# Where in a step TensorE multiplies the previous step's probabilities with the values

### What is the reference?

```python
scores = jnp.einsum('bhqd,bhkd->bhqk', q, k) / jnp.sqrt(jnp.asarray(HD, x.dtype))
causal = jnp.tril(jnp.ones((n, n), dtype=bool))
scores = jnp.where(causal, scores, jnp.asarray(-jnp.inf, scores.dtype))
probs = jax.nn.softmax(scores, axis=-1)
out = jnp.einsum('bhqk,bhkd->bhqd', probs, v)
out = out.transpose(0, 2, 1, 3).reshape(b, n, D)
return out @ Wo.T + bo
...
x = x + attention(layernorm(x)) + experts(layernorm(x))   # once for each layer
```

### What was edited?

The call of `attend` for the previous step's unit moves from behind the four pairs of maxima and scores to between the second pair and the third. What had followed it or stood before it keeps its order otherwise; no other engine's program changes.

```diff
@@ -1230,6 +1230,8 @@
                 if tile_turned(g):
                     turn_tokens(*tile_turned(g))
                 for j in range(GH):
+                    if j == 2 and unit(g - 1):
+                        attend(*unit(g - 1))
                     for piece in work[j:j + 1]:
                         maxima(*piece)
                     if j == 2:
@@ -1251,8 +1253,6 @@
                     turn_set(q, n)
                 for n, q in at_step(g, TURN):
                     turn_maxima(q, n)
-                if unit(g - 1):
-                    attend(*unit(g - 1))
                 for c, q in at_step(g, OT):
                     turn_output(q, c)
                 for _, q in at_step(g, [GATE_ROWS]):
```

### What did one profiled run look like?

One profiled execution on the slowest core, in us unless ns is written; L12 is line 12 of the kernel. 1 busy time (PEld: TensorE's weight loads), 2 busy tenths in 40 slices (PEclk: granted clock), 3 DMA queues, 4 the chain that ended last, 5 costly groups with the idle time before them and its releaser, 6 DMA issues.

```text
span 3206.0 us, 61821 instructions
## 1 busy us (share of the span) xinstructions
PE 3023.8 (94%) x19056; PEld 1584.5 (49%) x19056; DVE 2361.0 (74%) x7245; ACT 1980.2 (62%) x4954; POOL 1022.9 (32%) x1244
## 2 busy tenths in 40 slices
PE   5899999999999999999999999999999999999998
PEld 3454544445455554544446455454545545544443
DVE  5676768777786776878777687777878768787774
ACT  2466656566666666666666666666666666666665
POOL 4115134151422414334151341513324142241512
PEclk7999999999999999999999999999999999999999
DMA  6767455363554645446374564635547365453642
GB/s 188 206 164 219 125 155 151 105 199 114 179 180 147 181 128 164 138 132 180 105 217 131 162 179 126 194 93 161 164 131 217 120 183 153 146 163 95 185 132 76
DMA packets 328101, 496.01 MB, mean 155 GB/s; under 512 B 56832, under 2 KB 242656, under 8 KB 327776
## 3 DMA queue, kind: packets, MB, share of 16 engines
q1 hardware_dynamic: 293536, 416.99, 44.0%
q0 software_dynamic: 24576, 67.14, 6.8%
q10 hardware_dynamic: 9664, 7.93, 0.9%
HBM read 344.19 MB, written 152.84 MB: 155 GB/s over the span
## 4 chain that ended last, share of the span: by engine, by line
PE 80%; DVE 9%; issue 4%; ACT 3%; DMA 2%; SPq 1%; POOL 0%; another core or an unknown queue 0%; DVEq 0%; ACTq 0%; POOLq 0%
PE po L1137 16%; PE pmx L1087 15%; PE pst L1074 14%; PE pst L1121 10%; PE pmx L1207 6%; PE pst L1106 5%; PE pst L1218 4%; PE pmx L1176 4%; PE pst L1095 3%; DVE pmx L836 3%; PE pst L1143 2%; PE pmx L1155 2%; ACT probs L679 1%; DVE x L968 1%; DMA xg<-x_slots 1%
## 5 line engine op out<-in xcount | busy, mean ns | idle before, releaser
L679 ACT ACTIVATE probs<-pst 128x512 f32<-128x512 f32 (+3 forms) x3072 | 1406.3, 496 | 466.5 <-PE pst L1074 435.3
L590 POOL TENSOR_SCALAR_AFFINE_SELECT probs<-probs 128x512 f32<-128x512 f32 x512 | 325.8, 636 | 1820.7 <-ACT probs L679 1818.1
L832 DVE TENSOR_REDUCE rmax<-pmx 128x1 f32<-128x512 f32 x1024 | 669.2, 683 | 141.9 <-PE pmx L1087 133.5
L1074 PE MATMUL pst<-qs,k_first 98*128 98x512 bf16 (+3 forms) x2048 | 693.6, 344 | 42.8 <-issue 21.3
L836 DVE CUSTOM_DVE_ANT_0 pmx<-pmx,mask,rmax 128x128 f32<-128x128 f32 (+3 forms) x1024 | 538.8, 556 | 245.6 <-PE pmx L1087 203.2
L1087 PE MATMUL pmx<-k_first,qs 96*128 96x512 bf16 (+2 forms) x2048 | 671.3, 345 | 20.8 <-DVE rmax L836 5.7
L1137 PE MATMUL po<-probs,v 128*32 128x512 f32 (+3 forms) x6144 | 665.4, 505 | 4.5 <-POOL probs L590 4.5
L836 DVE CUSTOM_DVE_ANT_0 pmx<-pmx,mask 128x128 f32<-128x128 f32 (+3 forms) x1024 | 483.5, 510 | 178.0 <-PE pmx L1087 144.8
L1087 PEld LDWEIGHTS pmx<-k_first,qs 96*128 96x128 bf16 x2048 | 199.5, 99 | 366.7 <-issue 159.7
L1087 PE MATMUL pmx<-k_second,qs 96*128 96x128 bf16 (+3 forms) x1024 | 306.6, 304 | 27.9 <-DVE otok L948 14.1
L1074 PE MATMUL pst<-qs,k_second 98*128 98x512 bf16 (+3 forms) x1024 | 304.3, 303 | 14.6 <-ACT probs L679 11.1
(11 more groups left out here) (121 smaller groups left out, 3356.5 us busy)
## 6 DMA issues: line engine op xcount, KB each, us to landing
wt<-w_tiles SPq DMA_DIRECT2D x161, 513.0 KB
qk_parts<-parts SPq DMA_DIRECT2D x256, 192.0 KB
xg<-x_slots SPq DMA_DIRECT2D x368, 128.0 KB
y_slots<-ys SPq DMA_DIRECT2D x368, 128.0 KB
wt<-w_tiles SPq DMA_DIRECT2D x184, 256.0 KB
qs<-qk_parts SPq DMA_DIRECT2D x128, 192.0 KB
qs<-qk_parts SPq DMA_DIRECT2D x128, 128.0 KB
k_first<-qk_parts SPq DMA_DIRECT2D x64, 192.0 KB, 2.9
```

What stands on the lines that cost most here:

```text
L590: pool.affine_select(out=tri, in_=tri, compare_op=ALU.is_ge, fill=0.0, base=0, pattern=[[0, GH], [1, P]], channel_multiplier=-1).then_inc( ...
L679: act.activation(probs[:, u % 2, j, 0:w], ps[:, 0:w], ACT.Exp, scale=DH ** -0.5).then_inc(st_read, 1)
L832: dve.tensor_reduce(rmax0[:, col:col + 1], src, AX_X, ALU.max).then_inc(mx_read, 1)
L1074: pe.matmul(ps[:, 0:w], keys[0:SROWS, j, k % HT * P:(k % HT + 1) * P], qs[0:SROWS, set_no(q, n) % QRING, j, a:a + w], start=True, stop=Tru ...
```

### What were the times without the change?

| | before |
|---|---|
| time, median of 3 runs | 3202.75 us (3201.89 to 3211.81) |
| profiled execution, own time | 3207.84 us |
| its span | 3206.0 us |
| granted TensorE clock, mean | 0.978 of full speed |
| TensorE (PE) busy | 3023.8 us, 94% |
| VectorE (DVE) busy | 2361.0 us, 74% |
| ScalarE (ACT) busy | 1980.2 us, 62% |
| GpSimd (POOL) busy | 1022.9 us, 32% |
| chain that ended last | PE 80%, DVE 9%, issue 4%, ACT 3%, DMA 2%, SPq 1% |

### Faster or slower?

New time over old: 1.1034, so slower.

| | before | after |
|---|---|---|
| time, median (8 runs each) | 3205.8 us (3201.89 to 3211.81) | 3536.62 us (3528.94 to 3547.05) |
| ratio | | 1.1034, 95% interval 1.1014 to 1.1053 |
| span of the profiled execution | 3206.0 us | 3526.8 us |
| granted TensorE clock, mean | 0.978 | 0.983 |

What follows compares the result with a forecast made beforehand. The prediction took TensorE to bound the kernel, busy for 3023.8 us of 3206.0 us. Its sum was 3203 + 230 for mask waits - 130 given back, about 3300 us; it forecast 3290 us, range 3170 to 3400.

Steps and rivals of the forecast that it cites:

- smoother feeding: In VectorE's and ScalarE's emptying of PSUM banks: a third of their 385 us of the chain, 130 us, is given back.
- the change acts through waits: Whole kernel: no instruction is added or removed; one multiplication per step moves about half a step earlier, so only waits change.
- the mask is not ready in mid-step: Before TensorE's third pair: the moved `attend` would stand about 0.4 us, 0.45 with the release, and all matmuls behind it too.
- the mask's term: At the moved `attend`: the mask runs 512 times, each costing 0.45 us of waiting, 230 us in all.

### Why the prediction missed the time

The prediction said slower, 3290 us with 3170 to 3400; it was 3536.62 us. Its sum, 3303 us, was 3203 us, 230 more for waits on GpSimd's mask and 130 less for smoother feeding; what the runs show is 3206, 146 more for the mask, 97 more for the output bank and 88 more that no run isolated. The direction and one of the causes were right, two terms of the sum were not, and one cost was not seen.

**Right: the change acts through waits, and the mask is not ready in mid-step.** The mask took 0.64 us as before, TensorE's busy time rose by only 50 us (3023.8 to 3073.4), and `attend`, whose matmuls had waited 4.5 us for the mask, waited 152.4 us there and 301.2 us on the weight loads. TensorE's matmuls run in the order of its program, so one that waits holds all behind it. So says the Trainium skill, TensorE: Matmul & The Clock Gate, "Step-by-step: what each phase is for": only weight loads are pulled ahead, matmuls stay in program order. The trace agrees: after its score matmul of 1779.72 us, over at 1780.00, TensorE's matmuls stood still until the mask had ended at 1780.75 and `attend` started at 1780.81.

**Mis-sized: the mask's term, 512 x 0.45 = 230 us.** With GpSimd masking a spare tile, and otherwise at its pace, 146 us came back (the ratio to the kernel before fell from 1.1034 to 1.0578), 0.29 us for each mask. The matmuls' own wait for the mask had grown by nearly the same, from 4.5 to 152.4 us. The steps of masked units that are not the first of their set did grow by 239 us, which looks like the 230 us, but 85 us of that stayed with the mask on the spare tile and the first units back at the end of the step. The match of 239 and 230 is thus chance: the 239 us are the mask's wait and a rest of another kind.

**Failed: "130 us is given back".** The prediction took a third of the 385 us that VectorE and ScalarE held of the chain as waits that smoother feeding would shorten. Moving only the unmasked units that are not first, where the new place meets no wait, brought 16 us (ratio 0.9949), and those steps also shrank by only 21 us in the full change. With the mask on a spare tile and the first units of sets back at the end of the step there was no gain but 88 us of loss. A share of the chain says through which engine's work the chain ran; it does not say that another order shortens that work or the waits for it.

**Not seen: the hand-over of the output bank.** There is one bank for the products, in which a set of four or eight units adds up. The first unit of a set may be multiplied only when ScalarE has copied the bank of the set before, and that copy stands behind the first exponential in ScalarE's program. At the end of a step, before the change, it had been made at least 0.64 us earlier; in mid-step TensorE's matmuls waited for it 112 times of 128, 98.3 us. Moving the first units alone cost 108 us (ratio 1.0337), putting them back with the mask aside returned 97 us (1.0578 to 1.0274). The wait could have been read in the code: `attend` has a second wait, for `o_read`, and the prediction priced only the first. The Trainium skill, PSUM — Partial Sum Buffer, "Engine vs sequencer instructions", says that ScalarE's queue is strictly first in, first out; the trace agrees, as the copy began at 1793.37 us behind an exponential of 1792.90, 4.3 us after the bank's last product was done (about 1789.1), although ScalarE had stood idle until 1791.18 for an earlier instruction of its program:

```profile
1791.18 0.60 ACT L718 ACTIVATE parts<-pmx 128x512 bf16<-128x512 f32 x1 [2.12 <-PE pmx L1207]
```

The main cause of the 331 us is thus that `attend` now runs before its inputs are there: 146 us for GpSimd's mask and 97 us for the output bank, taken away one after the other on the chip. The other 88 us stayed when both were gone, and their cause is open. There the matmuls' waits for exponentials ahead of the scores had risen from 16.6 to 47.7 us and TensorE's busy time by 47 us; the weight loads waited longer, for exponentials and for VectorE's maxima. The waits for exponentials on both queues (90.2 to 233.8 us) do not price it: they rose to 144.7 us also with only the unmasked units that are not first moved, and that kernel was 16 us faster. The three kinds of units, moved one kind at a time, make 289 us, 42 us less than together.

### What carries over to other kernels?

Before an instruction of an in-order engine is moved earlier, list every wait that it has and find for each when its producer ends against the new place; the half step given up here was the slack that hid GpSimd's mask and ScalarE's copy of the bank. A gain from smoother feeding is only to be counted where a run or a row shows which wait gets shorter. Of the waits after a change, those of the matmuls came closest to what the runs gave back here: for mask and bank they grew by 148 and 98 us, and 146 and 97 us came back. Those of the weight loads did not. To take an engine off the path in an experiment, let it do the same work on a spare buffer: leaving the work out also changes its pace, and with it whatever that engine does next.

### What was not expected of the hardware?

With the whole change and the masks left out of GpSimd's program, GpSimd issued indirect transfers every 1.25 us in longer runs than before, and TensorE, VectorE and ScalarE then started nothing from 2292.0 to 2295.0 us while the DMA engines were 73% busy at 241 GB/s; in the next 12 us the granted clock was 0.73, partly its lower level of 1.2 GHz, and 512-column matmuls took 0.61 to 0.63 us instead of 0.38. The 192 steps of unmasked units that are not first took 193 us more in this kernel than in the full change, and that was gone (856.9 us) when GpSimd again masked between its transfers, on a spare tile. Gaps over 1.5 us in which none of the three engines is busy number 29 in that trace and 7 each in the traces before, after and with the mask on a spare tile. These gaps make only part of the 193 us. What holds the engines was not tried.
